# The attention output product from f16 halves, in three products, with new orders of work

## The diff under test

The output weights are split once, at the start, into f16 halves `woh` and `wol`, scaled by 64. The turned attention output is split in each turn: ScalarE writes the f16 half `OTh`, and VectorE, in a new step of its order (`o`), writes the remainder `OTl` and frees the bank. The product is now three f16 products to each of four tiles, and the add into `ys` takes the 64 out again. The f32 weights are loaded into a scratch region, after the other weights have been split there. The order strings of TensorE, ScalarE, VectorE and GpSimd are new.

```diff
-PE_ORDER = '11Vq222qVV11q2V2xV12VV22Vm11Vv11VV222v12V11zVVt12y11Vt2y12m2qV'
-PE_FIRST = {'1': 11, 'V': -11, 'q': 5, '2': 0, 'x': 0, 'm': 1, 'v': 2, 'z': 0, 't': -2, 'y': -2}
-ACT_ORDER = 'HqHEEqEHqHHExEHHEEEHHnvHEEvEHHEtHEHtHEHEqE'
+PE_ORDER = 'VV1q122qV12q22VxV11VV222Vm11Vv11VV2221v1VVz11Vt222yV11t2Vy2m1q'
+PE_FIRST = {'V': -11, '1': 11, 'q': 5, '2': 0, 'x': 0, 'm': 1, 'v': 2, 'z': 0, 't': -2, 'y': -2}
+ACT_ORDER = 'HqHEqEHqHEEHEHxHEEHEHnvHEEvEHHHtEEEtHHHEqE'
-DVE_ORDER = 'RNqRRNqNNqGRqNRNsNRGNxNmRRRRNvNGNRvNRzRRNyRRNyGmN'
-DVE_FIRST = {'R': 10, 'N': -1, 'q': 4, 'G': -3, 's': 0, 'x': 0, 'm': 1, 'v': 2, 'z': 0, 'y': -2}
-POOL_ORDER = 'LLLLLLLLLaLLLLLLL'
+DVE_ORDER = 'NRqRqNRNqRGNqNNsRRNGNxNmRRRRNvNGNRvRzRRNoNNyGRoRyNm'
+DVE_FIRST = {'N': -1, 'R': 10, 'q': 4, 'G': -3, 's': 0, 'x': 0, 'm': 1, 'v': 2, 'z': 0, 'o': -2, 'y': -2}
+POOL_ORDER = 'LLLLLLLLLLLaLLLLL'
...
-        OT = sb("OT", [128, 512], f32)
+        OTh = sb("OTh", [128, 512], f16)
+        OTl = sb("OTl", [128, 512], f16)
...
+        wos = w_st[:, 0:PAIRS * D].rearrange("p (a n) -> p a n", n=D)
...
-            sp.dma_start(wos[:, :, :], wo.rearrange("(a p) n -> p a n", p=128)).then_inc(wos_in, 16)
+            sp.wait_ge(wl_done, 3)
+            sp.dma_start(wos, wo.rearrange("(a p) n -> p a n", p=128)).then_inc(wos_in, 16)
...
+            act.wait_ge(wos_in, 16)
+            nc.scalar.activation(woh[:, :, :], wos, ACT.Copy, scale=WSCALE).then_inc(woh_done, 1)
...
+        def dve_second(dve):
+            dve.wait_ge(woh_done, 1)
+            nc.vector.scalar_tensor_tensor(out=wol[:, :, :], in0=wos, scalar=WSCALE, in1=woh[:, :, :],
+                                           op0=ALU.mult, op1=ALU.subtract).then_inc(wol_done, 1)
...
                 for g in range(4):
-                    last = nc.tensor.matmul(aux[:, 128 * g:128 * g + 128], OT[:, 128 * g:128 * g + 128],
-                                            wos[:, s // 2 % PAIRS, :], start=True, stop=True)
+                    part = slice(128 * g, 128 * g + 128)
+                    for i, (oo, ww) in enumerate(((OTh, woh), (OTh, wol), (OTl, woh))):
+                        last = nc.tensor.matmul(aux[:, part], oo[:, part], ww[:, s // 2 % PAIRS, :], start=(i == 0), stop=(i == 2))
...
-                nc.scalar.activation(OT[:, :], aux[:, :][:, ::-1], ACT.Copy).then_inc(aux_free, 1)
+                nc.scalar.activation(OTh[:, :], aux[:, :][:, ::-1], ACT.Copy).then_inc(oh_done, 1)
...
+            def dve_turned(dve, s):
+                dve.wait_ge(oh_done, s + 1)
+                nc.vector.tensor_tensor(OTl[:, :], aux[:, :][:, ::-1], OTh[:, :], ALU.subtract).then_inc(aux_free, 1)
...
-                    nc.vector.tensor_tensor(part, aux[:, :], part, ALU.add).then_inc(aux_free, 1)
+                    nc.vector.scalar_tensor_tensor(out=part, in0=aux[:, :], scalar=1.0 / WSCALE, in1=part,
+                                                   op0=ALU.mult, op1=ALU.add).then_inc(aux_free, 1)
```

More of the change, by code:

```diff
@@ L60 @@
          'H': NT * UNITS, 'L': NT * UNITS, 'G': 2 * UNITS, 'm': UNITS, 'q': 4 * ITERS, 'v': 2 * ITERS, 't': 2 * ITERS,
-         'y': 2 * ITERS, 'T': UNITS, 'W': ITERS, 'Q': ITERS, 'K': ITERS}
+         'y': 2 * ITERS, 'o': 2 * ITERS, 'T': UNITS, 'W': ITERS, 'Q': ITERS, 'K': ITERS}
 TOKENS = 2 * (B - 1)
@@ L158, in build @@
         wl = sb("wl", [128, 3 * H * DH], f16)
-        wos = sb("wos", [128, PAIRS, D], f32)
+        woh = sb("woh", [128, PAIRS, D], f16)
+        wol = sb("wol", [128, PAIRS, D], f16)
         hiT = sb("hiT", [128, 2, N], f16)
@@ L218, in build @@
         dft_in, steps_in, wos_in, fb_in = (sem(s) for s in ("dft_in", "steps_in", "wos_in", "fb_in"))
+        woh_done, wol_done, oh_done = sem("woh_done"), sem("wol_done"), sem("oh_done")
         p_dve = sem("p_dve")
@@ L482, in build @@
         TURN = {(k, half): 2 * k + place for k in range(3) for place, half in enumerate(HALVES)}
-        xt1 = {1: OT[:, :], 0: Pf[:, 0:512]}
+        xt1 = {1: Pf[:, 512:1024], 0: Pf[:, 0:512]}
         def in_tiles(a):
@@ L754, in pe_project_out @@
                 if s == 0:
-                    pe.wait_ge(wos_in, 16)
+                    pe.wait_ge(wol_done, 1)
                 for g in range(4):
-                    last = nc.tensor.matmul(aux[:, 128 * g:128 * g + 128], OT[:, 128 * g:128 * g + 128],
-                                            wos[:, s // 2 % PAIRS, :], start=True, stop=True)
+                    part = slice(128 * g, 128 * g + 128)
+                    for i, (oo, ww) in enumerate(((OTh, woh), (OTh, wol), (OTl, woh))):
+                        last = nc.tensor.matmul(aux[:, part], oo[:, part], ww[:, s // 2 % PAIRS, :], start=(i == 0), stop=(i == 2))
                 last.then_inc(aux_done, 1)
@@ L797, in act_high @@
                 if a == 5:
-                    act.wait_ge(wl_done, 3)
+                    act.wait_ge(wol_done, 1)
                 if a == NT:
@@ L963, in dve_out @@
                 if n % PAIRS == 0:
-                    nc.vector.tensor_tensor(ys[:, g:g + 4, :], aux[:, :].rearrange("p (g d) -> p g d", d=D),
-                                            bob[:, :].unsqueeze(1).to_broadcast([128, 4, D]), ALU.add).then_inc(aux_free, 1)
-                else:
-                    nc.vector.tensor_tensor(part, aux[:, :], part, ALU.add).then_inc(aux_free, 1)
+                    nc.vector.scalar_tensor_tensor(out=ys[:, g:g + 4, :], in0=in_tiles(aux[:, :]), scalar=1.0 / WSCALE,
+                                                   in1=bob[:, :].unsqueeze(1).to_broadcast([128, 4, D]),
+                                                   op0=ALU.mult, op1=ALU.add).then_inc(aux_free, 1)
+                else:
+                    nc.vector.scalar_tensor_tensor(out=part, in0=aux[:, :], scalar=1.0 / WSCALE, in1=part,
+                                                   op0=ALU.mult, op1=ALU.add).then_inc(aux_free, 1)
             def dve_norm(dve, slot):
@@ L1097, in _ @@
                         dve_max(dve, index)
+                        if index == 0:
+                            dve_second(dve)
                     elif what == 'q':
@@ L1103, in _ @@
                         dve_norm(dve, index)
+                    elif what == 'o':
+                        dve_turned(dve, index)
                     elif what == 'z':
```

## What the kernel has to compute

```python
q = (x @ Wq) ...; k, v = split(x @ Wkv) ...        # heads of 64
dots = einsum('bhid,bhjd->bhij', q, k) * scale + rel_bias
out = einsum('bhij,bhjd->bhid', softmax(dots), v)
out = out.transpose(0, 2, 1, 3).reshape(b, n, h * d) @ Wo + bo
x = x + layernorm(out)                             # out from layernorm(x)
x = x + layernorm(real(ifft(fft(x) @ w)) + bias)
```

## Where the time went without the edit

| quantity | before |
|---|---|
| median of 3 runs | 1337.95 us (1337.27 to 1338.34) |
| profiled execution | 1336.29 us, its span 1334.5 us |
| PE busy | 1266.2 us (95%) |
| ACT busy | 1201.0 us (90%) |
| POOL busy | 1153.9 us (86%) |
| DVE busy | 1135.6 us (85%) |
| chain that ended last, by engine | PE 57%, POOL 24%, ACT 10%, issue 5%, DVE 2% |

### Its profile

How to read it: one execution, slowest core, us unless ns; L and a number is a source line. 1 busy time by engine, 2 the same in 40 slices (tenths; PEclk the granted TensorE clock), 3 DMA queues, 4 the chain that set the end, 5 groups by cost and what they waited for, 6 DMA issues and landing times.

```text
span 1334.5 us, 42427 instructions
## 1 busy us (share of the span) xinstructions
PE 1266.2 (95%) x17506; PEld 818.8 (61%) x17506; DVE 1135.6 (85%) x2932; ACT 1201.0 (90%) x1492; POOL 1153.9 (86%) x718
## 2 busy tenths in 40 slices
PE   4699999999999999999999999999999999999973
PEld 2256666666666666666666666666666666666663
DVE  6889999988899888898989988988989999888714
ACT  5699999999999999998999999998999999999854
POOL 8499898898889899988998999988899999988970
PEclk9899999999999999999999999999999999999977
DMA  6733222333322233332223433222333422233010
GB/s 184 192 93 87 63 65 64 92 93 93 92 65 79 60 91 92 93 89 68 69 53 93 124 93 92 68 65 54 92 92 93 124 67 68 52 92 92 2 33 16
DMA packets 69793, 109.65 MB, mean 82 GB/s; under 512 B 11008, under 2 KB 33536, under 8 KB 69600
## 3 DMA queue, kind: packets, MB, share of 16 engines
q1 hardware_dynamic: 68960, 106.08, 29.5%
q10 hardware_dynamic: 640, 0.86, 0.3%
HBM read 53.06 MB, written 3.24 MB: 42 GB/s over the span
## 4 chain that ended last, share of the span: by engine, by line
PE 57%; POOL 24%; ACT 10%; issue 5%; DVE 2%; SPq 2%; DMA 1%; POOLq 0%; ACTq 0%; DVEq 0%
POOL PP L862 22%; PE st L687 14%; PE pre L687 7%; PE pv L702 6%; PE pv L704 6%; PE pv L703 6%; PE st L669 4%; PE aux L727 4%; ACT PP L802 4%; PE aux L757 3%; ACT P L785 3%; PE pre L669 2%; ACT ys L838 2%; PE aux L748 2%; PE aux L738 1%
## 5 line engine op out<-in xcount | busy, mean ns | idle before, releaser
L862 POOL TENSOR_TENSOR PP<-P,PP 128x1024 f16<-128x1024 f32 x512 | 1077.8, 2136 | 124.2 <-ACT PP L802 121.1
L802 ACT ACTIVATE PP<-P 128x1024 f16<-128x1024 f32 x512 | 525.3, 1055 | 1.0
L702 PEld LDWEIGHTS pv<-V,PP 128*128 128x128 f16 x4096 | 380.6, 99 | 94.4 <-issue 61.9
L901 DVE CUSTOM_DVE_ANT_0 st<-st,toep 128x1024 f32<-128x1024 f32 x342 | 421.5, 1246 | 12.0 <-issue 10.2
L702 PE MATMUL pv<-V,PP 128*128 128x65 f16 x4096 | 422.5, 194 | 7.1 <-POOL PP L862 5.5
L703 PE MATMUL pv<-V,PP 128*128 128x64 f16 x4096 | 421.3, 194 | 0.0
L704 PE MATMUL pv<-V,PP 128*128 128x65 f16 x4096 | 420.2, 196 | 0.0
L703 PEld LDWEIGHTS pv<-V,PP 128*128 128x128 f16 x4096 | 382.5, 97 | 24.6
L704 PEld LDWEIGHTS pv<-V,PP 128*128 128x128 f16 x4096 | 382.9, 98 | 0.0
L785 ACT ACTIVATE P<-st 128x1024 f32<-128x1024 f32 x341 | 346.4, 1025 | 32.9 <-DVE st L913 21.7
L687 PE MATMUL st<-q,k 128*128 128x512 f16 x1364 | 341.5, 380 | 6.5 <-ACT P L785 4.9
(11 more groups left out here) (146 smaller groups left out, 1331.2 us busy)
## 6 DMA issues: line engine op xcount, KB each, us to landing
toep<-brow_d SPq DMA_DIRECT2D x64, 480.0 KB, 4.6
q<-hiT SPq DMA_DIRECT2D x128, 128.0 KB, 2.4
k<-hiT SPq DMA_DIRECT2D x124, 128.0 KB, 2.3
near<-erow_d SPq DMA_DIRECT2D x64, 154.0 KB, 4.4
q<-loT SPq DMA_DIRECT2D x64, 128.0 KB, 2.4
k<-loT SPq DMA_DIRECT2D x64, 128.0 KB, 2.4
k<-far_d SPq DMA_DIRECT2D x62, 64.0 KB, 2.0
ys<-L_attn_x SPq DMA_DIRECT2D x7, 512.0 KB, 5.8
```

The costliest lines, as they stand in the source:

```text
L702: nc.tensor.matmul(acc, PP[:, u % 2, j, 0, part], v[:, DH:2 * DH + 1], start=(j == 0), stop=False)
L802: nc.scalar.activation(PP[:, u % 2, j, 0, :], P32[:, a % RING, :], ACT.Copy).then_inc(ph_done, 1)
L862: nc.gpsimd.tensor_tensor(PP[:, u % 2, j, 1, :], P32[:, a % RING, :], PP[:, u % 2, j, 0, :], ALU.subtract).then_inc(lo_done, 1)
L901: nc.vector.tensor_tensor_reduce(out=banks[:, :], in0=banks[:, :], in1=toep[:, u % 3, 128 * tile:128 * tile + N], scale=1.0, scalar=-3.0e3 ...
```

## Expected

TensorE was taken to bound the long middle, ScalarE close behind; 0.26 us less in each of 64 turns, about 17 us, nearly whole with VectorE's added 44 us covered, gave 1321 us, range 1307 to 1337.

## Timing with the edit

New time over old: 1.0038, so close to no change.

After the change the kernel takes 1341.8 us (median of 6 runs, 1341.45 to 1342.23), beside 1336.8 us before on the same chip: a ratio of 1.0038, with an interval from 1.0026 to 1.0051. It is slower by some 5 us, little but clear of the noise. In the profiled executions the span is 1340.2 us instead of 1334.5.

A forecast was written before the change was run, and what follows sets the result against it.

The forecast's parts named there:

- about 17 us of TensorE time: Output product on TensorE: 0.26 us less in each of 64 turns, about 17 us on the fullest engine.
- a turn of the product gets 0.26 us shorter: Output product: f32 form 1.09 us a turn, twelve f16 products 0.83 us, so 0.26 us less.
- the VectorE step takes 680 ns: New 128x512 subtraction out of the bank: 680 ns as in the token path, 64 times, 44 us.
- the saving comes through nearly whole: Whole kernel: the saving of about 17 us expected nearly whole, ACT at 95% as next limit, 1321 us.
- the cover: Between turn and product: three second-pass tiles, or one and a value tile, cover the new subtraction and longer bank hold.
- The weights' splitting at the start: Start of the kernel: splitting the output weights costs a microsecond or two, partly in idle time.
- The way named for a slower kernel, 1343 us: Bank hold not covered: half of 44 us as PE waits, 22 less 17, 5 us more; chance of slower 0.15.
- 99%: Steady middle, 700 to 1000 us: TensorE holds the kernel, PE busy 297.6 of 300 us.

## Looking back

### Why the prediction was wrong

The prediction was 1321 us, on the ground that about 17 us of TensorE time would come through nearly whole, with the new order of work as cover for the new VectorE step; measured were 1341.8 us beside 1336.8.

**The main cause.** The new orders cost about what the shorter product saves, and their price was not in the sum at all. The new VectorE step lies between the turned output and the product, and in the old orders it is not hidden: with the old orders and the new product the kernel took 1376.8 us, since TensorE stood 1.8 us a pair of heads for the step's result. With the new orders and the old f32 product it took 1351.2 us, some 15 us over the kernel before. The new product without the new step, in the new orders, took 1337.9 us, 13 less than that; the step brings it to 1341.8. So plus 15 for the orders, minus 13 for the product (with the splitting of the weights in it), plus 4 for what of the step still shows. The parts add up in this sequence; in the old orders product and step together cost 41.

**What the orders pay with.** TensorE goes in turn through a first pass of scores (for row maxima) and a second (for the exponentials). Its time from start to start, added up by kind of product, shows that after the change a pair gives 0.72 us in the output product (2.06 to 1.34) and takes 0.60 in the second pass and 0.16 in the rest. Of the 0.60, 0.38 is one first-pass tile that now follows three second-pass tiles directly: 0.28 is a wait until ScalarE has read a score bank, and 0.1 comes with the form of a first-pass product (0.31 us behind a product of 512 columns without a wait, where others take 0.22). The other 0.21 is a wait for VectorE's add to free the auxiliary bank: with the new orders and no new step this step of TensorE takes 0.30 us, with the new step 0.43, and 0.22 before. Put into the kernel before alone, the exchange of two letters that places the first-pass tile there cost 9 us. Taken out of the kernel after, it brought 1.7 us, which the noise does not separate, since the next first-pass tile then waited.

What holds the kernel after at 38.9 us a pair beyond these places is for the most part TensorE's own work. If every step from one kind of product to the next took the least that it took in any of these traces (0.31 us from the second to the first pass), a pair would need 37.1 us after the change, 37.6 with the new orders and the f32 product, and 37.4 before; this is an estimate from the traces. The 0.2 that the orders add to it is one more change to first-pass products and back, 11 a pair instead of 10, at about 0.1 us each way. The first eight pairs lose more, 3.8 us between the first and the 129th exponential, and 6.7 with the new orders and the f32 product, of which its later pace would make 3.5; why is left open.

**Step by step.** That a turn of the product gets 0.26 us shorter was right: by starts it is 0.26 in the new orders (1.86 to 1.34 us for a pair's two turns) as in the old (2.06 to 1.55). The rest of the 0.72 is the orders' doing. That the VectorE step takes 680 ns was right (685), and that the new order covers it nearly so: TensorE waited 0.8 us in 1000 for its result, but VectorE's add, queued behind it, frees the bank later, 0.13 us a pair or 4 us. That the saving comes through nearly whole holds in the new orders, where a pair without the step takes 38.84 us beside 39.33 with the f32 product, 0.49 of the 0.52; it is no rule, for in the old orders one f16 product with nothing added, 1.41 us a pair shorter, gave 0.35 us a pair, 14 us in all. The step that failed is the cover: the new order was taken as free, with no price in the sum, and alone it costs some 15 us, 0.44 us a pair. The weights' splitting at the start, put at a microsecond or two, cost some 3: the first exponential started 3.3 us later, 0.3 of it with the new orders alone. ScalarE waited 6.3 us for the load and VectorE 3.5 us for the half made from it. With the load ahead of the other batches' x, 2.3 us of that came back in the trace and stayed until the end.

**The other side.** The way named for a slower kernel, 1343 us, has nearly the measured time by luck: it let half of the new step's 44 us show as TensorE waits for the long-held bank, 22 us, and the step showed with 4. The rest of the loss is the orders' price.

**Why 99% misled.** PE was busy 595.0 of 600 us between 400 and 1000 us before and 595.1 after, and even in the run that lost 41 us it was 576.9. The records of matmuls overlap: that of a 128x512 product lasts 0.38 us and the next one starts after 0.22, so that of the 0.21 us of wait ahead of the turning of the row maxima only 0.05 show as idle time. The Trainium skill says of matmul busy time that it "is not a good measure of how close you are to roofline" (Perfetto Trace Analysis, Identifying the Most-Contended Engine), and names the busy share of the weight loads, with others, in its place. The traces agree on the first, with 595.0 us before and 595.1 after. The weight loads told the pace no better here: they fell from 386.7 to 380.1 us in the same 600 us with the change, and were 366.8 us both in the run that lost 41 us and in the one that gained 14 with one f16 product.

### What to carry to other kernels

A saving on the fullest engine is worth what the order of work leaves of it (0.49 of 0.52 us a pair in one order here, 0.35 of 1.41 in another): look at the time from one start to the next by kind of work, not at the busy share, and take away the work crudely in one run to see what part comes through. An added step on another engine between two pieces of the full engine's work needs cover, and cover moved from one place uncovers another; price the new order by putting it under the old work. A load that the first tiles don't need is kept out of the queues that lead to them, since what was lost here before the first tile stayed lost to the last.

### What the runs showed of the hardware

A subtraction of 128x512 on VectorE took 676 to 693 ns with one input in the bank (64 of them, after the change). With both inputs in SBUF, in the run that took the remainder from the unturned output, it took 691 to 694 ns 33 times and 1070 to 2494 ns 31 times, 1288 in the mean. Which of the two it was went by what GpSimd did at its start. All 31 long ones started while one of GpSimd's 128x1024 subtractions was running (2136 ns each, with inputs in SBUF as well) and ended 0.54 to 0.55 us after that one's end; none of the 33 short ones did. And the GpSimd subtraction that started under a long one took 2.57 to 2.59 us instead of 2.14, 30 times. One of the long ones on VectorE, and the two GpSimd subtractions beside it:

```profile
750.74 2.11 DVE L970 TENSOR_TENSOR OTl<-O,OTh 128x512 f16<-128x512 f32 x1
...
750.17 2.13 POOL L875 TENSOR_TENSOR PP<-P,PP 128x1024 f16<-128x1024 f32 x1
...
752.26 2.58 POOL L875 TENSOR_TENSOR PP<-P,PP 128x1024 f16<-128x1024 f32 x1
```

The Trainium skill (SBUF — State Buffer, SBUF: two separate sides) states that a VectorE operation with two SBUF inputs and a GpSimd operation that reads SBUF lock a shared port pair against each other for the whole instruction. The trace agrees: the one shown ended at 752.85, 0.55 us after the GpSimd subtraction that it had started under (752.30). In all, the 64 VectorE subtractions took 39 us more of VectorE time than from the bank (82.5 less 43.9), and the kernel took 23 us more than after the change and 27 more than without the step.
